# Expert blocks in three lists worked out on chip, six slots between the last mixes, second norm on VectorE

## What was changed

A block of the table is final as soon as its rows are all placed. At three points (after groups 4, 6 and 7 of 0 to 7) VectorE works out which blocks are allocated, not open and not yet taken, and puts 13, 8 and 18 block numbers into lists. SyncE sends a list to DRAM and back into one partition, reads each number into a register and loads that block. Six block slots stand between the last group's mixes, three more in the last routing, and the rest follow. The block buffers no longer share storage with the exponentials, their ring goes from 12 to 16, PSUM holds one transposed and one down product at a time instead of two, and the warming transposes ahead of the blocks are gone. The second norm is a subtract and multiply on VectorE, with GpSimd computing the power alone. The pipeline's loops are unrolled. Functions that were nested in the step take the group as argument, with the same body otherwise.

```diff
-    RING = 12
+    RING = 16
+    full = lambda r: -(-(G * (r + 1) - E * (P - 1)) // P)
+    STAGES = ((GROUPS - 4, full(GROUPS - 4)), (GROUPS - 2, full(GROUPS - 2) - full(GROUPS - 4)),
+              (GROUPS - 1, BLOCKS - full(GROUPS - 2)))
+    FIRST = (0, STAGES[0][1], STAGES[0][1] + STAGES[1][1], BLOCKS)
...
+    block_order = nc.dram_tensor("block_order", (BLOCKS, 1), I32, kind="Internal").ap()
...
-        block_in = [carve(ROW) for _ in range(RING)]
-        block_T = [carve(P) for _ in range(2)]
-        block_w1 = [carve(H + HC) for _ in range(2)]
-        hiddenT = [carve(H) for _ in range(2)]
-        block_y = [carve(D) for _ in range(2)]
-        block_out = [carve(D) for _ in range(RING)]
...
+        block_in = [sb(f"block_in{n}", [P, ROW])[:, :] for n in range(RING)]
+        block_T = [sb(f"block_T{n}", [P, P])[:, :] for n in range(2)]
+        block_w1 = [sb(f"block_w1{n}", [P, H + HC])[:, :] for n in range(2)]
+        hiddenT = [sb(f"hiddenT{n}", [P, H])[:, :] for n in range(2)]
+        block_y = [sb(f"block_y{n}", [P, D])[:, :] for n in range(2)]
+        block_out = [sb(f"block_out{n}", [P, D])[:, :] for n in range(RING)]
...
-        ps_in = lambda a: (ps_u, ps_m)[a % 2][:, 0:P]
-        ps_up = lambda a: ps_s[a % 2][:, 0:H]
-        ps_down = lambda a: ps_t[a % 2][:, 0:D]
+        CONSTS = 4 + E + T + 1 + 5 + 1 + 5
+
+
+
+        ps_in = ps_s[0][:, 0:P]
+        ps_up = lambda a: (ps_s[0][:, G:G + H], ps_s[1][:, 0:H])[a % 2]
+        ps_down = ps_s[1][:, G:G + D]
...
-            for n in range(2):
-                sp.wait_ge(rows_out[n], 16 + 16 * T * GROUPS // 2)
-            sp.wait_ge(pT_psum, KC * GROUPS)
-
-
-            for a in range(BLOCKS):
-                if a >= RING:
-                    sp.wait_ge(b_out[a % RING], 16 * (a // RING))
-                    apart(sp)
-                sp.dma_start(block_in[a % RING], table_blocks[a, :, :]).then_inc(b_in[a % RING], 16)
+            for n, (r, count) in enumerate(STAGES):
+                lo, hi = FIRST[n], FIRST[n + 1]
+                sp.wait_ge(ordered, n + 1)
+                sp.dma_start(block_order[lo:hi, :], order_i[0:count, n:n + 1],
+                             allow_slow_non_contiguous=True).then_inc(order_out[n], 16)
+                sp.wait_ge(order_out[n], 16)
+                sp.dma_start(order_row[0:1, lo:hi], block_order[lo:hi, :].rearrange("n c -> c n"),
+                             allow_slow_non_contiguous=True).then_inc(order_in[n], 16)
+                sp.wait_ge(order_in[n], 16)
+                for parity in range(2):
+                    sp.wait_ge(rows_out[parity], 16 + 16 * T * len(range(parity, r + 1, 2)))
+                for a in range(lo, hi):
+                    which = nc.values_load_multi_w_load_instructions(
+                        order_row[0:1, a:a + 1], engines=[mybir.EngineType.SP], min_val=0, max_val=BLOCKS - 1,
+                        skip_runtime_bounds_check_because="the number of one of the table's blocks")[1][0]
+                    if a >= RING:
+                        sp.wait_ge(b_out[a % RING], 16 * (a // RING))
+                        apart(sp)
+                    rows = table_blocks[bass.ds(which, 1), :, :].rearrange("n p c -> p (n c)")
+                    sp.dma_start(block_in[a % RING], rows).then_inc(b_in[a % RING], 16)
...
+                pool.tensor_tensor(rstd2[:, :], var2[:, :], minus_half[:, :], ALU.pow).then_inc(scale2, 1)
...
+            def scatter_outputs(lo, hi):
+
+                for a in range(lo, hi):
+                    pool.wait_ge(b_done, a + 1)
+                    pool.indirect_dma_start(
+                        out=out_rows, in_=block_out[a % RING], in_offset=None,
+                        out_offset=bass.IndirectOffsetOnAxis(
+                            ap=block_in[a % RING][:, C_TOKEN:C_TOKEN + 1].bitcast(I32), axis=0),
+                        bounds_check=last_token, oob_is_err=False).then_inc(b_out[a % RING], 16)
...
+            for i in range(GROUPS):
+                step(i)
+
+            scale_x1(LAST - 1)
+            scatter_outputs(0, 5)
+            number_rows(LAST - 1)
+            scale_x1(LAST)
+            scatter_outputs(5, 6)
+            scatter_rows(LAST - 1)
+            scatter_outputs(6, 7)
+            number_rows(LAST)
+            scatter_rows(LAST)
+            scatter_outputs(7, BLOCKS)
...
+            def norm2(r):
+                s = r % 2
+                dve.wait_ge(scale2, r + 1)
+                for j in range(T):
+                    dve.tensor_scalar(pay[:, s, j, 0:D], pay[:, s, j, D:2 * D], mv2[:, j, 0:1], rstd2[:, j:j + 1],
+                                      ALU.subtract, ALU.mult).then_inc(xn2_ready, 1)
...
+            def note_open_blocks(n):
+
+                dve.wait_ge(route, ROUTE_STEPS * (STAGES[n][0] + 1))
+                ordering_step(tt(open_end[:, n, :], nxt[:, :], cap[:, :], ALU.add))
+                after_ordering()
+                ordering_step(dve.scalar_tensor_tensor(open_end[:, n, :], cap[:, :], 0.0, open_end[:, n, :],
+                                                       ALU.is_gt, ALU.mult))
+                ordering_step(dve.tensor_copy(allocated[:, n, :], scan[:, 0, E - 1:E]))
+
+            def order_blocks(n):
+
+                if n < len(STAGES) - 1:
+                    after_ordering()
+                    ordering_step(tt(at_end[:, :, :], block_end[:, :].unsqueeze(2).to_broadcast([P, BLOCKS, E]),
+                                     open_end[:, n, :].unsqueeze(1).to_broadcast([P, BLOCKS, E]), ALU.is_equal))
+                    after_ordering()
+                    ordering_step(dve.reduce_sum(is_open[:, :], at_end[:, :, :], axis=AX.X))
+                    after_ordering()
+                    ordering_step(dve.scalar_tensor_tensor(free[:, :], block_number[:, :], allocated[:, n, :],
+                                                           is_open[:, :], ALU.is_lt, ALU.subtract))
+                    after_ordering()
+                    ordering_step(tt(free[:, :], free[:, :], taken[:, :], ALU.subtract))
+                else:
+                    after_ordering()
+                    ordering_step(tt(free[:, :], every[:, :], taken[:, :], ALU.subtract))
+                after_ordering()
+                ordering_step(dve.tensor_tensor_scan(up_to[:, :], every[:, :], free[:, :], 0.0, ALU.mult, ALU.add))
+                after_ordering()
+                ordering_step(tt(turn[:, :], up_to[:, :], free[:, :], ALU.mult))
+                if n < len(STAGES) - 1:
+                    ordering_step(dve.scalar_tensor_tensor(taken_now[:, :], up_to[:, :], float(STAGES[n][1]), free[:, :],
+                                                           ALU.is_le, ALU.mult))
+                    after_ordering()
+                    ordering_step(tt(taken[:, :], taken[:, :], taken_now[:, :], ALU.add))
+                after_ordering()
+                ordering_step(dve.scalar_tensor_tensor(matched[:, :], turn[:, :], slot_number[:, :], block_number[:, :],
+                                                       ALU.is_equal, ALU.mult, accum_out=order_f[:, n:n + 1]))
+                after_ordering()
+                dve.tensor_copy(order_i[:, n:n + 1], order_f[:, n:n + 1]).then_inc(ordered, 1)
...
+            expert_at = {}
+
+            def moe(a):
+
+                if a < BLOCKS:
+                    expert_at[a] = expert_of(dve, mybir.EngineType.DVE, a)
+                    wait(dve, b_relu, a - 1)
+                    dve.tensor_copy(block_w1[a % 2], w1_sb[:, bass.ds(expert_at[a], 1), :].rearrange("p a h -> p (a h)"))\
+                       .then_inc(b_w1, 1)
+                o = a - 2
+                if o < 0:
+                    return
+                rows = block_in[o % RING]
+                dve.wait_ge(b_down, o + 1)
+                tt(block_y[o % 2], ps_down, b2_rep[:, bass.ds(expert_at[o], 1), :].rearrange("p a d -> p (a d)"),
+                   ALU.add).then_inc(b_biased, 1)
+                dve.wait_ge(b_biased, o + 1)
+                dve.scalar_tensor_tensor(block_out[o % RING], block_y[o % 2], rows[:, C_PROB:C_PROB + 1],
+                                         rows[:, D:2 * D], ALU.mult, ALU.add).then_inc(b_done, 1)
...
+                if r == STAGES[0][0]:
+                    note_open_blocks(0)
+                    order_blocks(0)
...
+            weights(LAST)
+            moe(0)
+            residual(LAST - 1)
+            stats2_of(LAST - 1)
+            moe(1)
+            moe(2)
+            moe(3)
+            norm2(LAST - 1)
+            moe(4)
+            evacuate(LAST, 6)
+            moe(5)
+            choose(LAST - 1)
+            moe(6)
+            residual(LAST)
+            stats2_of(LAST)
+            probability(LAST - 1)
+            place_rows(LAST - 1, 0)
+            norm2(LAST)
+            place_rows(LAST - 1, 1)
+            note_open_blocks(1)
+            moe(7)
+            choose(LAST)
+            probability(LAST)
+            moe(8)
```

(328 more changed lines are left out.)

717 lines of the change are left out of this document (244 added, 473 removed).

## The program it belongs to

```python
def _layernorm(x, axis=-1, eps=1e-05):
    m = jnp.mean(x, axis=axis, keepdims=True)
    v = jnp.var(x, axis=axis, keepdims=True)
    return (x - m) / jnp.sqrt(v + eps)
...
        q = jnp.einsum('bne,de->bnd', x, Wq)
        k = jnp.einsum('bne,de->bnd', x, Wk)
        v = jnp.einsum('bne,de->bnd', x, Wv)
        logits = jnp.einsum('bnd,bmd->bnm', q, k)
        score = jax.nn.softmax(logits, axis=-1) * NORM_FACT
        att = jnp.einsum('bnm,bmv->bnv', score, v)
...
        scores = jax.nn.softmax(x @ w_router + b_router, axis=2)
        expert_probs = jnp.max(scores, axis=2)
        expert_idx = jnp.argmax(scores, axis=2)
        h = jax.nn.relu(jnp.einsum('bsd,edh->ebsh', x, w1) + b1[:, None, None, :])
        y = jnp.einsum('ebsh,ehd->ebsd', h, w2) + b2[:, None, None, :]
        onehot = jax.nn.one_hot(expert_idx, E, dtype=x.dtype)
        out = jnp.einsum('ebsd,bse->bsd', y, onehot)
        return out * expert_probs[..., None]
    x = L0_attn_x
    x = x + _L0_attn_ref(_layernorm(x, axis=-1), ...)
    x = x + _L0_ffn_ref(_layernorm(x, axis=-1), ...)
    return x
```

## Baseline

| | us |
|---|---|
| median of 3 runs | 262.93 |
| lowest, highest | 261.85, 263.90 |
| the profiled execution's own time | 261.99 |
| its span in the trace | 260.3 |
| busy: TensorE, VectorE, ScalarE, GpSimd | 227.2, 158.6, 143.3, 106.4 |

### One profiled run, no edit

One profiled execution on the slowest core, in us unless ns is written; L12 is line 12 of the kernel. 1 busy time (PEld: TensorE's weight loads), 2 busy tenths in 40 slices (PEclk: granted clock), 3 DMA queues, 4 the chain that ended last, 5 costly groups with the idle time before them and its releaser, 6 DMA issues.

```text
span 260.3 us, 5269 instructions
## 1 busy us (share of the span) xinstructions
PE 227.2 (87%) x1374; PEld 174.6 (67%) x1374; DVE 158.6 (61%) x590; ACT 143.3 (55%) x344; POOL 106.4 (41%) x183
## 2 busy tenths in 40 slices
PE   5989999999999999999999999971359999999910
PEld 5767666677676677676776776551358998998810
DVE  3587353768767859758658657336420678877720
ACT  2546565686685686586575565442101776676600
POOL 3850110411720730830801701704550477777770
PEclk9999999999999999999999999997559999999975
DMA  4999960001200211200211200200215555546200
GB/s 120 303 356 398 329 136 3 34 8 44 82 0 1 82 40 40 82 0 4 82 40 40 84 0 1 82 0 4 82 49 156 148 164 145 171 123 176 84 4 0
DMA packets 18759, 24.05 MB, mean 92 GB/s; under 512 B 4541, under 2 KB 14016, under 8 KB 18736
## 3 DMA queue, kind: packets, MB, share of 16 engines
q1 hardware_dynamic: 14672, 12.22, 16.9%
q0 software_dynamic: 4064, 11.56, 12.4%
HBM read 10.12 MB, written 12.01 MB: 85 GB/s over the span
## 4 chain that ended last, share of the span: by engine, by line
PE 70%; DVE 10%; issue 6%; POOL 5%; ACT 3%; DMA 1%; DVEq 1%; POOLq 1%; ACTq 0%
PE ps_u L949 18%; PE ps_s L924 17%; PE ps_t L936 9%; PE ps_s L1077 6%; PE ps_t L1085 4%; PE ps_s L895 3%; PE ps_m L979 3%; PE ps_m L961 2%; PE ps_m L887 2%; PE ps_m L973 2%; POOL expert_rows L432 2%; DVE probs L719 2%; POOL out L459 1%; DVE neg_max L528 1%; DVE probs L716 1%
## 5 line engine op out<-in xcount | busy, mean ns | idle before, releaser
L949 PE MATMUL ps_u<-probsT,values 128*128 128x512 f32 x128 | 65.6, 598 | 0.7 <-ACT probsT L781 0.7
L924 PE MATMUL ps_s<-keysT,qT 128*128 128x512 f32 (+1 forms) x192 | 54.3, 419 | 1.6 <-DVE keysT L503 1.0
L432 POOL DMA_INDIRECT expert_rows<-pay,position x32 | 32.2, 1007 | 49.0 <-DVE scan L649 40.4
L781 ACT COPY probsT<-ps_t 128x512 f32<-128x512 f32 x56 | 31.9, 584 | 31.3 <-PE ps_t L936 31.3
L772 ACT ACTIVATE probs<-ps_s,neg_max 128x1024 f32<-128x1024 f32 x32 | 35.8, 1117 | 20.9 <-DVE neg_max L528 10.5
L528 DVE TENSOR_REDUCE neg_max<-ps_s 128x1 f32<-128x1024 f32 x32 | 39.1, 1224 | 12.3 <-PE ps_s L924 11.5
L459 POOL DMA_INDIRECT out<-probs x39 | 38.0, 975 | 20.2 <-DVE probs L719 10.1
L924 PEld LDWEIGHTS ps_s<-keysT,qT 128*128 128x128 f32 x192 | 34.9, 188 | 13.8 <-issue 5.3
L936 PEld LDWEIGHTS ps_t<-ident,probs 128*128 128x128 f32 x256 | 30.7, 140 | 14.8 <-issue 8.1
L936 PE MATMUL ps_t<-ident,probs 128*128 128x128 f32 x256 | 37.2, 273 | 0.0
L862 ACT ACTIVATE probs<-ps_s,probs 128x128 f32<-128x128 f32 x78 | 24.4, 363 | 13.1 <-PE ps_s L1077 13.0
(11 more groups left out here) (109 smaller groups left out, 284.4 us busy)
## 6 DMA issues: line engine op xcount, KB each, us to landing
probs<-expert_rows SPq DMA_DIRECT2D x39, 130.0 KB, 2.3
expert_rows<-pad_rows POOLq DMA_DIRECT2D x1, 2600.0 KB, 20.1
expert_rows<-pad_rows POOLq DMA_DIRECT2D x1, 2470.0 KB, 12.1
values<-xn SPq DMA_DIRECT2D x8, 256.0 KB, 2.3
w_sb<-in_L_ffn_w SPq DMA_DIRECT2D x1, 1024.0 KB, 20.1
w_sb<-in_L_ffn_w SPq DMA_DIRECT2D x2, 512.0 KB, 20.4
out<-probs POOLq DMA_INDIRECT x39, 2.4
x_all<-in_L_attn_x SPq DMA_DIRECT2D x2, 256.0 KB, 3.1
```

Source lines behind the costliest of these rows:

```text
L432: pool.indirect_dma_start(out=table[:, :], out_offset=bass.IndirectOffsetOnAxis(ap=position[:, s, j:j + 1], axis=0), in_=pay[:, s, j, :], ...
L781: act.copy(probsT[:, c % 2, :], ps_t[c % 2][:, :]).then_inc(pT_copied[c % 2], 1)
L924: last = pe.matmul(ps_s[j % 2][:, h * G:(h + 1) * G], qT[:, s, qh, j * P:(j + 1) * P], keysT[:, kh, bass.ds(b * N + h * G, G)], start=(n = ...
L949: pe.matmul(ps_u[:, :], values[:, c, :], probsT[:, c % 2, :], start=(c == 0), stop=(c == KC - 1)).then_inc(mixed, 1)
```

## Measured

New time over old: 0.9669, so faster.

The changed kernel takes 254.23 us (median of 4 runs, 253.59 to 256.42) against 263.41 us of the kernel before in the same comparison; the ratio is 0.9669 with a 95% interval from 0.9624 to 0.9714. The span of the profiled execution is 253.1 us, 7.2 us under the 260.3 us of before.

What follows compares the result with a forecast made beforehand. Bound by last mixes, routing chain and table handoff, then 39 blocks paced by GpSimd's scatter. Terms -16.5 - 2 + 7 + 4 + 0.5 = -7 us, plus 1.5 us gain from filled waits: 254.5 us, range 245 to 262.

Steps and rivals of the forecast that it cites:

- the slots: Between the last mixes: six blocks push the last routing back by 6 x 1.2 = 7 us.
- the norm: Second norm on VectorE: GpSimd's shift steps and a ScalarE pass drop, 1.05 us pow stays, about 2 us go.
- waits that they fill: Slots between the mixes: 1.5 us of gain added for slots that fit into waits of the mixes.
- the older group's placing and three slots in the last routing: Inside the last routing chain: this placing and slots 6 to 8, 1.2 us each, estimated to add 4 us.
- way to a slower end: Mixes wait at each slot, some 2 us more at six slots; both late lists a handoff late: about 268 us.
- The handoff: Placing to first late block: 12 VectorE steps of 0.20 us, two transfers and a load at 2.3 us each, about 9.5 us.
- the pace at the end: After the last routing: GpSimd's scatter paces blocks at 1.27 us; 26 of 39 left, so 16.5 us less.

## Review

### Why the prediction was right, and which of its terms were off

**The main cause.** The gain is block work done while the last mixes, the last routing and the second list's handoff run. In the kernel before, TensorE worked 5.8 of the 17.3 us of the last routing, and then waited, or ran warming transposes, for 10.1 us. In the changed kernel 13 of 39 blocks have been transposed, and eleven of them are wholly through TensorE, when the first late block arrives: 41.2 us from there to the last scatter instead of 54.0 us. With the three lists kept and the slots taken out, so that all blocks ran after the routing, the kernel took 263.82 us instead of 254.23 us, no faster than the 263.0 us of the kernel before beside it. All else that the change brought (the lists, the larger ring, the norm, the unrolled loops) was in that run, so in this kernel the whole gain hangs on the slots. That run does not show that lists are worth nothing by themselves: its blocks started 4.2 instead of 10.1 us after the placing, and the time was lost again to the single buffer for the down product and to a cold start, at a granted clock of 0.50 for 5 us.

**What the slots cost.** The prediction took six blocks between the mixes at 1.2 us and estimated 7 us, less 1.5 us for waits that they fill, and 4 us more for the older group's placing and three slots in the last routing, less 2 us for the norm: together 7.5 us of delay. The placing ended 5.5 us later. The slots were the term that it priced too high: a block in a slot took 0.11 + 0.45 + 0.45 = 1.0 us of TensorE, and with the slots taken out the placing ended at 191.8 us, so that all nine slots together cost about 4 us (3.6 us, by a run that stood 0.6 us further back at 141 us already). The prediction's way to a slower end was that in-order engines make the mixes wait at each slot. That did not come true: TensorE was busy 21.69 of the 22 us there, and waited 0.2 us.

**The handoff is replaced, not removed.** The prediction gave the way from the placing to the first late block about 9.5 us, where 9 us had stood. This step held in its sum: 10.25 us against 10.1 us before for the scatters, the load and the warming. Its parts were off both ways: the list took VectorE 3.1 us where 2.4 us were forecast, its two transfers 2.6 us where 4.6 us were, the number's read 0.5 us where nothing was, and the block's load 3.7 us where 2.3 us were. With the list sent twice the kernel took 258.36 us; the delay of 2.4 us came through whole to the end, and 0.7 us of slow clock with it. The page "DMA: Bandwidth & Descriptors" of the Trainium skill, section "Latency and other measured facts", says that a small transfer cannot beat an HBM round trip of about 800 ns whatever its size; the list's two transfers, of 32 bytes, took 1.14 and 1.47 us here, which agrees.

**The term that was mis-sized: the pace at the end.** The prediction kept the scatter's 1.27 us a block as the pace and took 13 x 1.27 = 16.5 us off; 12.8 us came off. The change also left only one PSUM bank for the down product, so TensorE and VectorE took turns at it: 1.39 us a block. With two banks the pace fell to 1.27 us and the kernel to 252.43 us, a span of 250.7 instead of 253.1 us. The change was known to hold one down product at a time; the prediction put no time to it. The rest of the gap is the count: when block 13 came, GpSimd, which the prediction had as the pacing engine, had 31 scatters ahead of it and not 26: two of the 13 blocks were not through TensorE, and three more had waited behind the last groups' table rows in its queue. So with two banks too, only 14.8 us come off (39.2 us from block 13 to the last scatter).

**Why the number lies so near.** The terms summed to -8.5 us. With the measured ones in their place (5.5 for 7.5 us of delay, 0.2 for 0.5, -12.8 for -16.5) the sum is -7.1 us, and the spans of the two profiled executions differ by 7.2 us. So the errors were of opposite sign and mostly cancelled. The medians differ by 9.2 us, two microseconds more than these two spans; that 254.5 us lies within 0.3 us of the measured 254.23 us is in part luck.

**The norm.** The prediction took about 2 us off for it. From the last aggregate to the first step on the logits the changed kernel took 6.3 us where the kernel before took 7.8 us (183.16 to 189.42, and 177.08 to 184.87), so 1.5 us came off there: 1.1 us in the norm itself (2.97 instead of 4.04 us), the rest mostly in the transposes behind it (0.67 instead of 1.13 us). With the norm put back as it was, the kernel took 256.93 us, 3.0 us more by the ratios. Its own chain was 1.0 us longer (3.98 against 2.97 us), the transposes behind it 0.5 us, and 1.1 us was lost to a lower clock when block 13 came. The remainder was not followed up.

**A cost that the prediction did not have.** TensorE's last logits ended 2.0 us later than before (157.98 against 156.00 us). The first logits started 1.3 us later (14.84 instead of 13.52 us), of which 0.7 us was left at 145 us. There another 1.3 us was added: VectorE makes the first list from 142.6 to 145.9 us, the next row maximum stands behind it, and TensorE waits 1.1 us for a copy that ScalarE does only after the exponentials of that row maximum. No run took the list out, so that this is its price is read from the trace only; why the first logits start later was not followed up.

### What to carry to other kernels

When a phase waits for all of its input, ask which part of the input is final early, and put that work into the idle time of a dependent chain: the gain is the work that leaves the tail; here preloading its data alone gained nothing. Price the handoff of the late part by the chain that really leads to it, and count what the pacing engine still has in its queue when that part comes. When a change merges two buffers into one, write down the loop through that buffer, (read) + (release) + (write) + (signal), and compare it with the pace of the phase.

### What the runs showed of the hardware

TensorE's busy time hid a wait. In the changed kernel's tail, where each down product waits for VectorE's read of the one before, the row gives TensorE 11.94 of 12 us:

```profile
220.00:232.00 12.00, 11.94 (x79) 10.02 (x79) 8.11 (x26) 7.67 (x26) 8.28 (x10) 1.00 0.69 195
```

In the same 12 us the kernel with two banks for the down product does more:

```profile
220.00:232.00 12.00, 11.68 (x90) 10.38 (x88) 8.87 (x30) 8.48 (x31) 8.99 (x10) 1.00 0.68 185
```

It runs 90 matmuls instead of 79 and shows less busy time. With nine matmuls a block that is 1.17 us of busy time a block instead of 1.36 us, so about 0.2 us a block of waiting had been counted as busy. The weight loads, the second figure of the row, rise from 10.02 to 10.38 us. The page "Trainium Kernel Development and Optimization" of the Trainium skill, section "Best Practices", says to judge the distance to roofline by MFU and the busy share of the weight loads (LDWEIGHTS) and not by matmul busy time, and that consistent bubbles can mean that SBUF or PSUM ran out. The two rows agree with the first, and that a second bank took the wait away agrees with the second.

In two runs a delay cost more than its length. With the norm put back, and with the second list sent twice, block 13 came 1.9 and 2.4 us later, after TensorE had waited 0.8 and 2.7 us for it instead of 0.5 us. The granted clock was 0.71 and 0.70 in the 5.5 us after 205.5 us, where the changed kernel had 1.00, and four matmuls of the first two blocks took 0.85 instead of 0.45 to 0.51 us. That cost another 1.1 and 0.7 us.
